# A gated cross-attention and mixture-of-experts layer: the attention stage's order in four slots per batch

### Which function is being tuned?

```python
# xattn: 16 heads of 16, q from layernorm(x), k and v from ctx, rotary positions on q and k
q = rope(layernorm(x) @ Wq.T + bq); k = rope(ctx @ Wk.T + bk); v = ctx @ Wv.T + bv
out = softmax(q @ k.T * 16 ** -0.5) @ v
x = x + tanh(g_xattn) * (out @ Wo.T + bo)
# ffn: 16 experts, each takes its top 64 of the 128 tokens of every batch
h = layernorm(x)
p = softmax(silu(h @ router_w1) @ router_w2, over tokens)
weights, picks = top_k(p, 64)
expert_out = (silu(h[picks] @ w1) * (h[picks] @ w2)) @ w3
x = x + tanh(g_ffn) * scatter_add(picks, expert_out * normalised weights)
```

### What does the change do?

One step still advances every batch of the pipeline by one place, but the instructions of each engine are laid out in four slots, one per chunk of heads; blank lines in the new step functions part the slots. In the new order every chunk's P is transposed one slot after its exponentials, and multiplied with V a slot later. Besides the order:

- The second norm's 1/std of batch t-2 and the first's of batch t+5 are computed by one pair of GpSimd instructions on two columns, where there were two pairs on one column. A third small GpSimd instruction makes -mean/std of the first norm.
- x normed (`xn`) is written by ScalarE as x * (1/std) + (-mean/std), where VectorE wrote it as (x - mean) * (1/std).
- The high half of the second norm's output (`H`, HI) is copied by GpSimd, one step later, where VectorE copied it.
- VectorE's one-element `memset` before each moments, `max` and `match_replace` instruction is gone.
- x is transposed one batch later (t+3 where it was t+4); the router's two products stand in other places, now in the bank `T_ps` where they were in `qk_bank`; the transposes of the selection change banks the other way. The rotation on GpSimd works on batch t+2 where it was t+3.
- SyncE's transfers of a step are the same in another order; ctx is loaded one step later.

The core of the diff (the step functions of ScalarE, VectorE and GpSimd are reordered in the same manner as TensorE's, which is shown whole):

```diff
--- before.py
+++ after.py
...
-        r1_ps = qk_bank[:, 0:P]
-        r2_ps = qk_bank[:, P:P + E]
+        r1_ps = T_ps[:, 0:P]
+        r2_ps = T_ps[:, P:P + E]
...
-            def rstd(n, which, mv, ve, rs, used):
-                pool.wait_ge(mv, n + 1)
-                pool.tensor_tensor(ln_ve[:, which:which + 1], ln_mv[:, which, 1:2], eps[:, :],
-                                   ALU.add).then_inc(ve, 1)
-                pool.wait_ge(ve, n + 1)
-                need(pool, used, n)
-                pool.tensor_tensor(ln_rs[:, which:which + 1], ln_ve[:, which:which + 1],
-                                   minus_half[:, :], ALU.pow).then_inc(rs, 1)
+            def rstd(t):
+
+                cols = slice(0 if has(t + 5) else 1, 2 if has(t - 2) else 1)
+                if has(t + 5):
+                    pool.wait_ge(s_ln1_mv, t + 6)
+                    need(pool, s_xn_ready, t + 5)
+                if has(t - 2):
+                    pool.wait_ge(s_ln2_mv, t - 1)
+                    need(pool, s_h_sb, t - 2)
+                pool.tensor_tensor(ln_ve[:, cols], ln_mv[:, cols, 1], eps[:, cols], ALU.add).then_inc(s_ln_ve, 1)
+                pool.wait_ge(s_ln_ve, t + 6)
+                pool.tensor_tensor(ln_rs[:, cols], ln_ve[:, cols], minus_half[:, cols],
+                                   ALU.pow).then_inc(s_ln_rstd, 1)
+                if has(t + 5):
+                    pool.wait_ge(s_ln_rstd, t + 6)
+                    pool.tensor_scalar(ln_shift[:, :], ln_mv[:, 0, 0:1], ln_rs[:, 0:1], -1.0, ALU.mult,
+                                       ALU.mult).then_inc(s_ln1_shift, 1)
...
+                if has(t - 3):
+                    n = t - 3
+                    pool.wait_ge(s_h_sb, n + 1)
+                    pool.tensor_copy(keep["H"][:, n, HI, :], h32[:, :]).then_inc(s_h_hi, 1)
+                    pool.wait_ge(s_h_hi, n + 1)
+                    pool.tensor_tensor(keep["H"][:, n, LO, :], h32[:, :], keep["H"][:, n, HI, :],
+                                       ALU.subtract).then_inc(s_h_lo, 1)
...
+                if has(t + 5) or has(t - 2):
+                    rstd(t)
...
             def step(t, par, part=None, g=None, r=None):
                 if has(t - 1):
-                    weigh_v(t - 1, 3, 1 - par)
-                if has(t):
-                    scores(t, 2, par)
-                    turn_p(t, 0)
+                    turn_p(t - 1, 3)
+                if has(t):
+                    scores(t, 1, par)
+                if has(t - 1):
+                    weigh_v(t - 1, 2, 1 - par)
+                if has(t + 3):
+                    turn_x(t + 3, 1 - par)
                 if part == "softmax":
                     turn_logits(g, t)
-                if has(t - 3):
-                    route_1(t - 3)
+                if part == "places":
+                    turn_routing(g, t)
+
+                if has(t):
+                    turn_p(t, 0)
+                    scores(t, 2, par)
+                if has(t - 1):
+                    weigh_v(t - 1, 3, 1 - par)
+                if has(t - 2):
+                    project_out(t - 2)
+
                 if has(t):
                     turn_p(t, 1)
                     scores(t, 3, par)
                 if has(t + 3):
+                    if part == "softmax":
+                        pe.wait_ge(s_tk_exp, g + 1)
+                    if part == "places":
+                        pe.wait_ge(s_tk_keep, g + 1)
                     project_qk(t + 3, 1 - par)
-                if part == "places":
-                    turn_routing(g, t)
+                if has(t):
+                    weigh_v(t, 0, par)
+                if has(t - 4):
+                    route_2(t - 4)
+
+                if has(t):
+                    turn_p(t, 2)
                 if has(t + 1):
                     scores(t + 1, 0, 1 - par)
                 if has(t):
-                    weigh_v(t, 0, par)
-                    turn_p(t, 2)
+                    weigh_v(t, 1, par)
+                if has(t - 3):
+                    route_1(t - 3)
                 if has(t + 2):
                     project_v(t + 2, par)
-                if has(t):
-                    weigh_v(t, 1, par)
-                    turn_p(t, 3)
-                if has(t + 4):
-                    if part in ("softmax", "places"):
-                        pe.wait_ge(s_tk_exp if part == "softmax" else s_tk_keep, g + 1)
-                    turn_x(t + 4, par)
-                if has(t + 1):
-                    scores(t + 1, 1, 1 - par)
-                if has(t - 1):
-                    project_out(t - 1)
-                if has(t):
-                    weigh_v(t, 2, par)
-                if has(t - 3):
-                    route_2(t - 3)
 
             slots(pe, step)
...
+                if has(t + 4):
+                    n = t + 4
+                    act.wait_ge(s_ln1_shift, n + 1)
+                    act.wait_ge(s_x_in_done, 16 * (n + 1))
+                    need(act, s_xT_ps, n)
+                    act.activation(xn[:, :], x_in[:, par, :], ACT.Identity, bias=ln_shift[:, 0:1],
+                                   scale=ln_rs[:, 0:1]).then_inc(s_xn_ready, 1)
...
-            def tick(use):
-
-                dve.memset(spare[:, use:use + 1], 0.0)
-
-            def norm_stats(n, which, in_, stat):
+            def norm_stats(n, which, in_, stat, mv):
+                need(dve, mv, n)
                 dve.bn_stats(ln_st[:, which, :], in_).then_inc(stat, 1)
 
             def norm_moments(n, which, stat, mv, used):
                 need(dve, used, n)
                 dve.wait_ge(stat, n + 1)
-                tick(which)
                 dve.bn_aggr(ln_mv[:, which, :], ln_st[:, which, :]).then_inc(mv, 1)
...
-                if has(t - 2):
-                    n = t - 2
-                    dve.wait_ge(s_h_sb, n + 1)
-                    dve.tensor_copy(keep["H"][:, n, HI, :], h32[:, :]).then_inc(s_h_hi, 1)
-                if has(t + 5):
-                    norm_moments(t + 5, 0, s_ln1_stat, s_ln1_mv, s_ln1_rstd)
...
-                if has(t + 5):
-                    n = t + 5
-                    dve.wait_ge(s_ln1_rstd, n + 1)
-                    need(dve, s_xT_ps, n)
...
+                if has(t - 2):
+                    n = t - 2
+                    dve.wait_ge(s_ln_rstd, n + 8)
+                    need(dve, s_h_lo, n)
+                    norm_apply(h32[:, :], x1[:, par, :], 1).then_inc(s_h_sb, 1)
...
```

More of the change, by code:

```diff
@@ L91, in attention_phase @@
         sixteen = sb("sixteen", [P, P], F16)
-        eps = sb("eps", [P, 1])
-        minus_half = sb("minus_half", [P, 1])
+        eps = sb("eps", [P, 2])
+        minus_half = sb("minus_half", [P, 2])
         zeros = sb("zeros", [P, P])
@@ L105, in attention_phase @@
         ln_rs = sb("ln_rs", [P, 2])
+        ln_shift = sb("ln_shift", [P, 1])
         xn = sb("xn", [P, D])
@@ L183, in attention_phase @@
         s_ln1_mv = sem("ln1_mv")
-        s_ln1_ve = sem("ln1_ve")
-        s_ln1_rstd = sem("ln1_rstd")
+        s_ln_ve = sem("ln_ve")
+        s_ln_rstd = sem("ln_rstd")
+        s_ln1_shift = sem("ln1_shift")
         s_xn_ready = sem("xn_ready")
@@ L309, in step @@
             def step(t, par):
[L310 to L314, removed]
+                if has(t + 4):
+                    n = t + 4
+                    need(sp, s_xT_ps, n - 1)
+                    need(sp, s_c_in_done, 16 * n)
+                    sp.dma_start(c_in[:, par, :], io["ctx"][n]).then_inc(s_c_in_done, 16)
+                if has(t - 3):
+                    n = t - 3
+                    sp.wait_ge(s_h_lo, n + 1)
+                    need(sp, s_r1, n)
+                    need(sp, s_hT_in, 16 * n)
+                    sp.dma_start_transpose(hT[:, :, :, :].rearrange("p a k q -> p (a k) q"),
+                                           keep["H"][:, n, :, :].rearrange("p a d -> p (a d)")
+                                           ).then_inc(s_hT_in, 16)
                 if has(t - 1):
@@ L319, in step @@
                     sp.dma_start(x_res[:, 1 - par, :], io["x"][n]).then_inc(s_xr_in, 16)
+                if has(t - 2):
+                    n = t - 2
+                    need(sp, s_x1_out, 16 * n)
+                    sp.wait_ge(s_x1_done, n + 1)
+                    sp.dma_start(io["out"][n], x1[:, par, :]).then_inc(s_x1_out, 16)
                 if has(t - 1):
@@ L327, in step @@
                                            att16[:, :, :].rearrange("p a d -> p (a d)")).then_inc(s_attT_in, 16)
+                if has(t + 6):
+                    n = t + 6
+                    need(sp, s_xn_ready, n - 1)
+                    sp.wait_ge(s_x_in_done, 16 * n)
+                    sp.dma_start(x_in[:, par, :], io["x"][n]).then_inc(s_x_in_done, 16)
                 if has(t + 2):
@@ L411, in step @@
             def step(t, par, part=None, g=None, r=None):
+                if has(t - 3):
+                    n = t - 3
+                    pool.wait_ge(s_h_sb, n + 1)
```

(142 more changed lines are left out.)

104 lines of the change are left out of this document (11 added, 93 removed).

### What did one profiled run look like?

How to read it: one execution, slowest core, us unless ns; L and a number is a source line. 1 busy time by engine, 2 the same in 40 slices (tenths; PEclk the granted TensorE clock), 3 DMA queues, 4 the chain that set the end, 5 groups by cost and what they waited for, 6 DMA issues and landing times.

```text
span 3015.0 us, 63432 instructions
## 1 busy us (share of the span) xinstructions
PE 2804.4 (93%) x21424; PEld 1822.3 (60%) x21424; DVE 1923.9 (64%) x3973; ACT 1783.4 (59%) x3692; POOL 2000.9 (66%) x1980
## 2 busy tenths in 40 slices
PE   5788888888859999999999999999999999999998
PEld 4566666666636666666666666666666666666665
DVE  4888888888855555555555555555555555555555
ACT  4777777777745555555555555555555555555553
POOL 5777777777626666666666666666666666666666
PEclk8988889988869999999999999999999999999999
DMA  4665444455526666666656665656656666666664
GB/s 87 107 107 107 109 108 108 105 108 107 91 79 131 123 130 127 127 130 123 130 126 133 124 131 123 130 129 125 130 124 132 126 132 124 130 124 130 129 125 84
DMA packets 455871, 358.42 MB, mean 119 GB/s; under 512 B 224129, under 2 KB 390017, under 8 KB 455553
## 3 DMA queue, kind: packets, MB, share of 16 engines
q1 hardware_dynamic: 381824, 287.23, 37.2%
q0 software_dynamic: 73728, 67.14, 20.3%
HBM read 228.43 MB, written 75.50 MB: 101 GB/s over the span
## 4 chain that ended last, share of the span: by engine, by line
PE 70%; ACT 0%; POOL 0%; DVE 0%; issue 0%; POOLq 0%
PE Y_ps L42 22%; PE G_ps L42 22%; PE V_ps L42 22%; PE X_ps L1109 4%; PE sel_ps L1150 0%; ACT X L1179 0%; POOL out_dram L1314 0%; ACT W L1179 0%; POOL U L1324 0%; DVE Y L1254 0%; DVE pick L1242 0%; POOLq L1313 0%
## 5 line engine op out<-in xcount | busy, mean ns | idle before, releaser
L1324 POOL TENSOR_TENSOR U<-u,U 128x512 f16<-128x512 f32 x512 | 642.8, 1255 | 641.4 <-ACT U L1179 641.4
L1314 POOL DMA_INDIRECT out_dram<-Y,slot_row x512 | 804.7, 1572 | 85.9 <-issue 81.3
L1179 ACT ACTIVATE X<-X_ps 128x512 f16<-128x512 f32 x500 | 298.7, 597 | 820.4 <-PE X_ps L1109 820.4
L1229 DVE SCALAR_TENSOR_TENSOR W<-w_raw,W 128x1024 f16<-128x1024 f32 x384 | 470.5, 1225 | 490.7 <-ACT W L1179 490.7
L42 PE MATMUL Y_ps<-W,U 128*128 128x256 f16 x6144 | 754.1, 273 | 1.8 <-POOL U L1324 1.8
L42 PE MATMUL G_ps<-X,W 128*128 128x512 f16 x3072 | 747.8, 380 | 2.2 <-ACT X L1179 2.2
L42 PE MATMUL V_ps<-X,W 128*128 128x512 f16 x3072 | 747.0, 379 | 0.0
L42 PEld LDWEIGHTS Y_ps<-W,U 128*128 128x128 f16 x6144 | 599.4, 98 | 174.8 <-issue 2.0
L42 PEld LDWEIGHTS V_ps<-X,W 128*128 128x128 f16 x3072 | 299.9, 98 | 363.7 <-issue 0.8
L42 PEld LDWEIGHTS G_ps<-X,W 128*128 128x128 f16 x3072 | 290.0, 97 | 254.8 <-ACT X L1179 2.7
L1282 DVE SCALAR_TENSOR_TENSOR u<-V_ps,sg 128x512 f32<-128x512 f32 x512 | 351.1, 686 | 144.0 <-PE V_ps L42 141.9
(11 more groups left out here) (138 smaller groups left out, 2716.8 us busy)
## 6 DMA issues: line engine op xcount, KB each, us to landing
w_raw<-in_w_dram SPq DMA_DIRECT2D x384, 512.0 KB, 3.7
x_in<-in_x_dram SPq DMA_DIRECT2D x64, 128.0 KB, 2.3
c_in<-in_ctx_dram SPq DMA_DIRECT2D x64, 128.0 KB, 2.4
x_res<-in_x_dram SPq DMA_DIRECT2D x64, 128.0 KB, 2.4
out_dram<-x SPq DMA_DIRECT2D x64, 128.0 KB, 2.0
out_dram<-Y,slot_row POOLq DMA_INDIRECT x512, 3.8
QT<-QS SPq DMA_TRANSPOSE x64, 3.3
KT<-KS SPq DMA_TRANSPOSE x64, 3.6
```

Of the source, the lines that this page charges most:

```text
L1179: return act.activation(out, in_, ACT.Copy, scale=scale)
L1229: return dve.scalar_tensor_tensor(out=out, in0=in_, scalar=scale, in1=hi, op0=ALU.mult, op1=ALU.subtract)
L1314: pool.indirect_dma_start(out=out_rows, out_offset=bass.IndirectOffsetOnAxis(ap=slot_row[:, i % 2, t:t + 1], axis=0), in_=Y[:, t, :], in_o ...
L1324: pool.tensor_tensor(U[:, i % 2, LO, f, :], u32[:, f % 2, :], U[:, i % 2, HI, f, :], ALU.subtract).then_inc(s_u_lo, 1)
```

### What were the times without the change?

| | before |
|---|---|
| median of 3 runs | 3016.85 us (3015.19 to 3017.99) |
| the profiled execution, its own time | 3016.89 us |
| its span in the profile | 3015.0 us |
| PE (TensorE) busy over the span | 2804.4 us, 93% |
| DVE (VectorE) busy | 1923.9 us, 64% |
| ACT (ScalarE) busy | 1783.4 us, 59% |
| POOL (GpSimd) busy | 2000.9 us, 66% |
| chain that ended last | 70% PE, in the expert stage's products |

### Did it help?

The edit saved 2.4% of the run time.

| | before | after |
|---|---|---|
| median | 3016.68 us | 2943.70 us (2940.64 to 2947.70) |
| ratio to before | | 0.9759, 95% interval 0.9742 to 0.9776 |
| span of the profiled execution | 3015.0 us | 2945.9 us |
| first instruction of the expert stage's gather | 870.5 us | 801.2 us |
| batches in the window 300 to 700 us, by P's exponentials / 16 | 514 / 16 = 32.1 | 552 / 16 = 34.5 |

The account below looks back on a forecast made before the run. Waits through in-order lists were taken to bound the attention stage; 1.2 us saved in each of 64 batches is 77 us, so 3017 - 77 = 2940 us, 2885 to 3005 in 8 of 10 cases.

Parts of the forecast that it names:

- A loop of waits sets the pace, and no engine is full: Attention stage: waits through in-order lists set 12.5 us per batch; VectorE, nearest to full, is busy 10.7 us.
- ScalarE's waits for the minima: Attention stage: ScalarE stands 41.5 us of 400 ahead of the exponentials until VectorE's minima arrive.
- The moved work is not the path; the order counts: Attention stage: work moved between engines is off the path; what counts is whether the new order closes the waits.
- VectorE falls to about 9.6 us per batch: VectorE, attention stage: losing xn (0.74 us), H's copy (0.28) and small memsets brings it from 10.7 to about 9.6 us.
- The price of `xn`: VectorE, attention stage: moving x normed to ScalarE was to take 0.74 us per batch off VectorE.
- The gap to the fullest engine shrinks from 1.8 to 1.4 us: Attention stage: batch time minus fullest engine shrinks; with TensorE at 10.2 us or less, 11.3 us per batch, 77 us saved.
- The way to the other side: GpSimd: H's halves and router's halves delay the rotation ScalarE awaits; 0.5 us per batch more gives 3049 us; slower 0.13.

### Why was the prediction right, and where not?

**The main cause.** In the kernel before, a closed loop through GpSimd's in-order list set a batch of the attention stage to 12.42 us, though GpSimd was busy only 9.1 us of it. In each batch it stood 2.59 us for ScalarE's `att` (the high half of the attention's output), which lay behind QS and KS (those of the rotated q and k) and four exponentials, all of which had waited for GpSimd's rotation. And it stood 0.73 us for VectorE's `r_a` (the router's activation, which GpSimd splits into `aT`), behind a norm `h` that had waited for GpSimd's 1/std. In the new order both waits have nearly gone: 11.2 and 1.7 us of 400, where they were 72.6 and 23.3. ScalarE makes `att` ahead of QS and KS, and GpSimd has the low halves of QS and KS, H's halves and a part of the rotation to do between its 1/std and `aT`. With the new order but xn, H's copy and the memsets back on VectorE the kernel took 2958.0 us, 58 of the 73 us. With that work moved in the old order it took 3058.8 us, 43 us more than before. And in the old order, 0.40 us more on GpSimd for H's copy cost 27.1 us, 0.42 us for each of 64 batches: it lay in the loop in full. That the 58 us come from those two waits and not from another part of the new order is read from the traces; no run has the new order of GpSimd and ScalarE without that of TensorE and VectorE.

**A loop of waits sets the pace, and no engine is full.** Right. What the prediction left open was which loop, and it named VectorE as the engine nearest to full and ScalarE's waits for the minima. It was the loop through GpSimd's list. ScalarE's idle time ahead of the exponentials is still 37.4 us of 400 after the change, where it was 41.5, so that wait was no sign of the loop.

**The moved work is not the path; the order counts.** Right for the new order: with xn alone back on VectorE the kernel took 2943.99 us, the same as the changed one, and with 1/std in two pairs 2940.72 us. Only H's copy and the memsets off VectorE show, 14 us. For H's copy and the shift the text counted only GpSimd's busy time, 9.4 us; in the old order both lay on the path, and the work that was meant to help made the kernel slower.

**VectorE falls to about 9.6 us per batch.** This step failed: it fell from 10.65 to 10.34. The price of `xn` was read as the instruction's own. Its mean was 745 ns, where `h`, of the same shape and operation, took 412 ns; in batches where it started together with a product of GpSimd's rotation it took 0.92 to 0.93 us. With `xn` gone the stretching went to others: `h` rose from 412 to 597 ns and `r_a` from 284 to 549, 0.45 us per batch, and five instructions of the selection (`t_p`, `t_w`, `t_pm`, `t_wt`, `t_pos`) from 5.2 to 16.4 us of 400, 0.3 us per batch. ScalarE came to 9.56 us as forecast (9.4 to 9.7), GpSimd to 9.11 against 9.4.

**The gap to the fullest engine shrinks from 1.8 to 1.4 us, so 11.3 us per batch and 2940 us.** The sum doesn't close as written: 1.4 us above TensorE's 10.2 is 11.6 us per batch, or 2959 us; 11.3 needs a fullest engine of 9.9 us. Between 300 and 700 us the fullest engine was VectorE with 10.34 us, the gap 1.25 and the batch 11.59. And one pace was taken for the whole stage, where batches took 10.4 us ahead of the top-64 selection and 11.55 with it. The first 14 batches brought some 16 us and the others the rest, 1.14 us per batch on average, near the 1.2 forecast. So the time, 2943.7 us, is near the forecast by luck: an engine set too low for the later batches met a gain in the early ones that the text didn't foresee. The gap itself had no reason behind it but the reading of the lists.

**The way to the other side: H's halves ahead of the rotation hold ScalarE.** It didn't come: between 300 and 700 us ScalarE waited 0.3 us in all for the rotation after the change, where it had been 32.9; QS and KS now stand at the end of its third slot. In the old order H's copy ahead of the rotation did lengthen that wait, to 42.5 us, and cost 27 us in all.

**What stays open** is what sets the new order's 10.4 us, and 11.55 with the selection. It isn't GpSimd's list (0.7 us more in it cost nothing). VectorE busy 96% of the time (with xn back on it) was as fast as at 89%, yet H's copy and the memsets cost it 14 us, and with the selection, which is mostly VectorE's work, batches take 1.2 us more. It is near VectorE's list, but no run isolated it. TensorE's granted clock moves with the pace too: in the changed kernel it was 0.99 ahead of the selection (90 to 170 us) and 0.92 with it (180 to 660 us), in the kernel before 0.89 in both. No run parts what the selection costs from what the clock does.

### What carries over to other kernels?

When no engine is full, take the engine's timeline over one period and ask of each wait whether what it waits for had itself waited for this engine. Where the pieces of work and such waits add up to the period, an instruction added to that list costs its whole length, even on an engine that is busy 73% as here, and work moved onto it to relieve a fuller engine makes the kernel slower. What helped here was to have its inputs made earlier in the other lists, or to put other work of its own ahead of taking them, for both of its waits at once; one block moved alone added a wait elsewhere. A loop of this kind also hides work: the old order kept its pace when the selection began, and with the loop open the batches got 1.2 us longer.

### What did the runs show of the hardware?

An instruction of VectorE that runs beside one of GpSimd can take twice its time and more. In the changed kernel's timeline:

```profile
512.35 0.68 POOL L475 TENSOR_TENSOR KS<-qkr,KS 128x256 f16<-128x256 f32 x1
512.36 0.82 DVE L836 TENSOR_SCALAR h<-x,ln_mv,ln_rs 128x256 f32<-128x256 f32 x1
...
513.72 0.71 POOL L427 TENSOR_TENSOR H<-h,H 128x256 f16<-128x256 f32 x1
...
513.83 0.76 DVE L919 SCALAR_TENSOR_TENSOR r_a<-r_t,r_z 128x128 f32<-128x128 f32 x1
```

`h` (0.41 us in the kernel before) ends 0.15 us behind GpSimd's instruction, and `r_a` (0.28 us) 0.16 us behind the next. The selection's `t_pos`, 0.28 us at its shortest, takes 1.36 us beside the 1.27 us of `rot_a`. VectorE's minima and P's low halves, which read PSUM, stayed between 0.62 and 0.69 us in all 256 of each. The Trainium skill, "SBUF — State Buffer", section "Who interferes with whom", has it that a VectorE instruction with two SBUF inputs contends with a GpSimd instruction that reads SBUF, and that one in a two-port mode contends with GpSimd too, where whichever issues first holds the shared ports for the whole instruction and the other blocks. The trace agrees that the second ends behind a running GpSimd instruction; but `h` ends only 0.15 us behind it, less than its own 0.41 us, so not all of its recorded time lies behind the other. Which mode `h` and `xn` run in, no run here shows. So a mean in a table of lines can hold another engine's time: the shortest of the same shape is the instruction's own price.

GpSimd's loop above was added up from the starts of its instructions. The Trainium skill, "Perfetto Trace Analysis", section "GPSIMD Engine Instruction", advises start-to-start spacing, since GpSimd's reported spans are unreliable; here spans and spacing differ by little (H's low half 0.67 us, the next instruction of that list 0.63 us later).

On ScalarE x normed with a scale and a bias from SBUF took 585 ns for 128x256, where a copy of `att` of that size to fp16 took 417 ns. On GpSimd 1/std of two columns took 701 ns where one column took 548.
